# Layer 0 of a four-layer graph network: the next graph's preparation at earlier steps, and its split parts stacked apart

**Profiler page.** How to read it: one execution, slowest core, us unless ns; L and a number is a source line. 1 busy time by engine, 2 the same in 40 slices (tenths; PEclk the granted TensorE clock), 3 DMA queues, 4 the chain that set the end, 5 groups by cost and what they waited for, 6 DMA issues and landing times. The chain is left out here.

```text
span 2095.8 us, 36839 instructions
## 1 busy us (share of the span) xinstructions
PE 1662.8 (79%) x13620; PEld 1056.3 (50%) x13620; DVE 1600.5 (76%) x2710; ACT 1339.4 (64%) x1751; POOL 124.7 (6%) x130
## 2 busy tenths in 40 slices
PE   2888877888778657799998976777877657999997
PEld 1333333433334336677776765556655553455544
DVE  3676867878778855788888999898898856766674
ACT  2665645656556448676677798898888834455453
POOL 0000100101100010000000000000000000000000
PEclk7988989899999859899999988889998879999999
DMA  7545263352533231111111111122211211000000
GB/s 208 131 101 122 64 145 86 93 134 69 134 93 102 69 114 42 41 42 44 48 41 52 41 68 66 62 63 72 70 64 62 71 56 40 11 11 20 10 11 20
DMA packets 74923, 146.51 MB, mean 70 GB/s; under 512 B 11937, under 2 KB 34722, under 8 KB 74754
## 3 DMA queue, kind: packets, MB, share of 16 engines
q1 hardware_dynamic: 74754, 144.23, 24.4%
HBM read 101.85 MB, written 8.78 MB: 53 GB/s over the span
## 5 line engine op out<-in xcount | busy, mean ns | idle before, releaser
L1068 ACT ACTIVATE g<-s_all,steep_d 128x1024 fp8e4<-128x1024 f32 x608 | 642.4, 1136 | 39.6 <-DMA s_all<-s_rows 18.4
L1003 PE MATMUL acc<-parts,g 128*128 128x102 bf16 (+1 forms) x6144 | 414.1, 228 | 29.3 <-DVE sums L1159 21.7
L1003 PEld LDWEIGHTS acc<-parts,g 128*128 128x128 fp8e4 x6144 | 398.2, 99 | 62.3 <-issue 45.6
L985 PE MATMUL post<-parts,edge 128*128 128x396 bf16 (+1 forms) x1024 | 232.4, 383 | 86.4 <-DVE base L1167 86.4
L561 ACT ACTIVATE e<-s_ps 128x1024 f32<-128x1024 f32 x256 | 248.6, 1023 | 24.8 <-PE s_ps L420 18.3
L1152 DVE TENSOR_TENSOR g<-g,edge 128x1024 int32<-128x1024 int32 x192 | 228.0, 1219 | 34.6 <-ACT g L1068 34.6
L706 DVE SCALAR_TENSOR_TENSOR e<-e,bound 128x1024 f32<-128x1024 f32 x160 | 188.8, 1214 | 34.6 <-ACT e L561 33.5
L416 PE MATMUL s_ps<-qs,ks 128*128 128x512 f32 x512 | 200.6, 503 | 9.9 <-issue 8.0
L432 PE MATMUL sum_ps<-e,pick 128*32 128x256 f32 x2048 | 144.5, 402 | 71.7 <-DVE e L703 42.5
L985 PEld LDWEIGHTS post<-parts,edge 128*128 128x128 fp8e4 x1024 | 101.8, 102 | 193.4 <-issue 107.9
L567 ACT ACTIVATE chunk<-ctx_ps 128x512 f32<-128x512 f32 x128 | 76.4, 597 | 178.6 <-PE ctx_ps L441 178.6
(11 more groups left out here) (158 smaller groups left out, 2117.1 us busy)
## 6 DMA issues: line engine op xcount, KB each, us to landing
s_all<-s_rows SPq DMA_DIRECT2D x96, 512.0 KB, 3.6
inv_all<-inv_rows SPq DMA_DIRECT2D x256, 128.0 KB, 2.9
qs<-split SPq DMA_DIRECT2D x128, 128.0 KB, 3.1
ks<-split SPq DMA_DIRECT2D x128, 128.0 KB, 2.4
x<-in_x SPq DMA_DIRECT2D x8, 512.0 KB, 6.8
inv_rows<-inv SPq DMA_DIRECT2D x32, 128.0 KB, 1.7
adj_in<-in_adj SPq DMA_DIRECT2D x8, 512.0 KB, 4.3
out_x<-x SPq DMA_DIRECT2D x8, 512.0 KB, 3.2
```

Source lines behind the costliest of these rows:

```text
L985: ins = pe.matmul(self.post[:, it % 2, 0:H * 3 * W1].rearrange("p (h k c) -> p h k c", h=H, k=3), self.c.edge[:, jt, it * P:(it + 1) * P], ...
L1003: ins = pe.matmul(self.acc[:, bank, o:o + self.NS], self.g[:, h % RING, jt, it * P:(it + 1) * P], self.upper[par][:, jt, h, :, :].rearrang ...
L1068: act.activation(self.g[:, h % RING, jt, :], self.s_all[:, h % 2, :], ACT.Relu, bias=self.steep_d[par][:, jt, h:h + 1], scale=STEEP, satur ...
```

**Starting point.**

| | us |
|---|---|
| time, median of 3 runs | 2105.55 (2104.94 to 2108.16) |
| profiled execution, its own time | 2097.68 |
| profiled execution, span | 2095.8 |
| PE busy | 1662.8 (79%) |
| DVE busy | 1600.5 (76%) |
| ACT busy | 1339.4 (64%) |
| scores of layer 0: first and last start | 50.2 and 708.1 |

**Computes.**

```python
h = jnp.maximum(_layernorm(x, axis=-1), 0.0)
x = x + _L0_gnn_ref(h, adj, ...)
...
def _L0_gnn_ref(x, adj_matrix, Wq, bq, Wk, bk, Wv, bv, Wo, bo, gamma, beta):
    q = (x @ Wq.T + bq).reshape(B, N, H, Dh).transpose(0, 2, 1, 3)
    ...                                      # k and v alike
    scores = einsum('bhnd,bhjcd->bhnjc', q, kc) / sqrt(Dh)
    scores = clip(scores, -10.0, 10.0)
    scores = where(mask == 0, -10.0, scores)
    attn = softmax(scores, axis=-1)
    ctx = einsum('bhnjc,bhjcd->bhnd', attn, vc)
    ...
    out = ctx @ Wo.T + bo
    out = out + x
    out = (out - mu) * rsqrt(var + EPS) * gamma + beta
    return out
```

**Patch.** The copies of the upper and of the lower part get semaphores of their own; the steps of the next graph's preparation come about three steps earlier (turn 4 to 2, q 7 to 4, v 12 to 6, k 9 to 8, v now ahead of k), the output of half 0 moves into its own stage (step 14), that of half 1 to step 11, and the input norm's statistics are taken for two graphs ahead. The diff, cut to its core:

```diff
-    STACK = 16 * COPIES * H
+    STACK = 16 * (COPIES // 2) * H
-    FIRST_HALF, SECOND_HALF = (7, 9, 11, 13), (15, 1, 4, 6)
+    FIRST_HALF, SECOND_HALF = (7, 9, 11, 13), (15, 1, 3, 6)
 # SP
+            def stack(n, dst, part, copies, computed, stacked):
+                sp.wait_ge(computed, n + 1)
+                for copy in copies:
                     for h in range(H):
+                        sp.dma_start(dst[copy * DH:(copy + 1) * DH, h, :].bitcast(F32),
+                                     split[h * DH:(h + 1) * DH, part, :].bitcast(F32)).then_inc(stacked, 16)
+            def stack_q_hi(n, par):
+                stack(n, qs[par], 0, (0, 1), q_hi, q_hi_stacked)
+            def stack_q_lo(n, par):
+                stack(n, qs[par], 1, (2, 3), q_split, q_lo_stacked)
+            def stack_k_hi(n, par):
+                stack(n, ks[par], 0, (0, 2), k_hi, k_hi_stacked)
+            def stack_k_lo(n, par):
+                stack(n, ks[par], 1, (1, 3), k_split, k_lo_stacked)
...
-                inverses(b, 0, 0)
+                if more:
+                    wait_apart(c, sp, s_ready, 32 * b + 64)
+                    inverses(b, 0, 0, lambda: stack_q_hi(b + 1, 1 - par))
+                    stack_q_lo(b + 1, 1 - par)
+                else:
+                    inverses(b, 0, 0)
                 inverses(b, 0, 1)
                 if more:
-                    wait_apart(c, sp, s_ready, 32 * b + 64)
-                    stack_q(b + 1, 1 - par)
-                    stack_k(b + 1, 1 - par)
+                    stack_k_hi(b + 1, 1 - par)
+                    stack_k_lo(b + 1, 1 - par)
                 inverses(b, 1, 0)
 # POOL, stage
-                if more:
-                    nm.pool_rstd(pool, b + 1)
                 if not first:
                     rstd_out(b - 1, 0)
+                if not (isinstance(b, int) and b >= B - 2):
+                    pool.wait_ge(nm.h_ready, nm.upto(b + 1))
+                    nm.pool_rstd(pool, b + 2)
+                if not first:
                     rstd_out(b - 1, 1)
 # PE, stage
-                    if not first and i == 1:
-                        output(b - 1, 0)
...
+                    if more:
+                        if i == 2:
+                            turn(n, 1 - par)
+                        elif i == 4:
+                            q(n)
+                        elif i == 6:
+                            pe.wait_ge(q_split, n + 1)
+                            vv(n)
+                        elif i == 8:
+                            pe.wait_ge(v_ready, n + 1)
+                            k(n)
+                    if i == 11 and not first:
+                        if more:
+                            pe.wait_ge(k_split, n + 1)
+                        output(b - 1, 1)
+                    elif i == 14:
+                        ...
+                        output(b, 0)
 # ACT: which semaphore frees the upper part of split
             def q(n):
-                high(n, q_projected, bq, q_hi, k_stacked, STACK * (n + 1))
+                high(n, q_projected, bq, q_hi, k_hi_stacked, STACK * (n + 1))
             def k(n):
-                high(n, k_projected, bk, k_hi, q_stacked, STACK * (n + 1))
+                high(n, k_projected, bk, k_hi, q_hi_stacked, STACK * (n + 1))
 # ACT, stage: normed(b - 2, 1) at 0 -> normed(b - 1, 1) at 13; normed(b - 1, 0) 4 -> 1;
 #             act_h 3 -> 0, h_t 6 -> 3, q 8 -> 5, k 11 -> 9, v_out 13 -> 7
 # DVE
-            def low(n, hi_done, bias, done):
+            def low(n, hi_done, bias, done, free):
                 dve.wait_ge(hi_done, n + 1)
+                dve.wait_ge(free, STACK * (n + 1))
 # DVE, stage: residual half 0: (b - 1) at 2 -> (b) at 15; half 1: 14 -> 12;
 #             update half 0: 5 -> 2; half 1: (b - 2) at 1 -> (b - 1) at 14;
 #             low of q 8 -> 5, of k 11 -> 10; statistics (b + 1) at 0, 1 -> (b + 2) at 4, 5;
 #             x + beta out of update to step 7
 # DVE, prepare: low of q after bounds(0); low of k after bounds(1), raise_bounds and
 #               the statistics of graph 1
```

More of the change, by code:

```diff
@@ L240, in layer0 @@
         nm = Norm(c, 0, aux)
-        q_projected, q_hi, q_split, q_stacked = (c.sem(f"q_{k}") for k in ("projected", "hi", "split", "stacked"))
-        k_projected, k_hi, k_split, k_stacked = (c.sem(f"k_{k}") for k in ("projected", "hi", "split", "stacked"))
+        q_projected, q_hi, q_split, q_hi_stacked, q_lo_stacked = (
+            c.sem(f"q_{k}") for k in ("projected", "hi", "split", "hi_stacked", "lo_stacked"))
+        k_projected, k_hi, k_split, k_hi_stacked, k_lo_stacked = (
+            c.sem(f"k_{k}") for k in ("projected", "hi", "split", "hi_stacked", "lo_stacked"))
         v_projected, v_ready, late_ready = c.sem("v_projected"), c.sem("v_ready"), c.sem("late_ready")
@@ L283, in _, with inverses @@
             load_x(1, x_loaded[1])
-            def stack(n, par, dst, parts, split_done, stacked):
-                sp.wait_ge(split_done, n + 1)
-                for copy in range(COPIES):
+            def stack(n, dst, part, copies, computed, stacked):
+                sp.wait_ge(computed, n + 1)
+                for copy in copies:
                     for h in range(H):
[L289 to L296, removed]
-            def prepare(n, par):
-                stack_q(n, par)
-                stack_k(n, par)
-            def inverses(b, half, group):
+                        sp.dma_start(dst[copy * DH:(copy + 1) * DH, h, :].bitcast(F32),
[8 more added lines that the diff above has]
+                stack(n, ks[par], 1, (1, 3), k_split, k_lo_stacked)
+            def prepare(n, par):
+                stack_q_hi(n, par)
+                stack_q_lo(n, par)
+                stack_k_hi(n, par)
+                stack_k_lo(n, par)
+            def inverses(b, half, group, between=lambda: None):
                 m = 2 * b + half
@@ L308, in inverses @@
                 for p in (2 * group, 2 * group + 1):
+                    if p % 2:
+                        between()
                     wait_apart(c, sp, pair_weighed, 4 * m + p + 3)
@@ L355, in prepare @@
                 pool.partition_all_reduce(norm[:, :], square[:, :], P, RADD).then_inc(wa_steps, 1)
+                pool.wait_ge(nm.h_ready, nm.upto(0))
+                nm.pool_rstd(pool, 1)
             def rstd_out(b, half):
@@ L381, in _ @@
         def _(pe):
-            pe.sem_inc(v_projected, 1)
             pe.sem_inc(s_ready, 64)
@@ L396, in k @@
             def k(n):
-                pe.wait_ge(q_split, n + 1)
                 project_rows(pe, aux, wk[:, :], c.h_t).then_inc(k_projected, 1)
             def vv(n):
-                pe.wait_ge(k_split, n + 1)
                 project_nodes(pe, aux_t, c.h_t, wv[:, :]).then_inc(v_projected, 1)
@@ L458, in stacks @@
             def stacks(n):
-                pe.wait_ge(q_stacked, STACK * (n + 1))
-                pe.wait_ge(k_stacked, STACK * (n + 2))
+                pe.wait_ge(q_hi_stacked, STACK * (n + 1))
+                pe.wait_ge(q_lo_stacked, STACK * (n + 1))
+                pe.wait_ge(k_hi_stacked, STACK * (n + 2))
+                pe.wait_ge(k_lo_stacked, STACK * (n + 2))
             def stage(b, par, first, more):
@@ L479, in stage @@
                             scores(*after, hp)
-                    if not first and i == 1:
-                        if isinstance(b, int) and b == 1:
-                            pe.wait_ge(const_stored, 48)
-                        output(b - 1, 0)
[L484 to L497, removed]
+                    if more:
[4 more added lines that the diff above has]
+                        elif i == 6:
+                            pe.wait_ge(q_split, n + 1)
+                            vv(n)
[4 more added lines that the diff above has]
+                        if more:
+                            pe.wait_ge(k_split, n + 1)
+                        output(b - 1, 1)
+                    elif i == 14:
+                        if first:
+                            pe.wait_ge(const_stored, 48)
+                            pe.wait_ge(k_split, n + 1)
+                        output(b, 0)
             def tail():
@@ L501, in tail @@
                 values(B - 1, 1, STEPS - 1)
-                output(B - 1, 0)
                 output(B - 1, 1)
@@ L510, in _ @@
             act.sem_inc(chunk_copied, 1)
-            act.sem_inc(k_stacked, STACK)
+            act.sem_inc(k_hi_stacked, STACK)
+            act.sem_inc(k_lo_stacked, STACK)
             act.wait_ge(loaded, 80)
             def h_t(n):
-                act.wait_ge(v_projected, n + 1)
                 if not (isinstance(n, int) and n == 0):
@@ L525, in q @@
             def q(n):
-                high(n, q_projected, bq, q_hi, k_stacked, STACK * (n + 1))
+                high(n, q_projected, bq, q_hi, k_hi_stacked, STACK * (n + 1))
             def k(n):
-                high(n, k_projected, bk, k_hi, q_stacked, STACK * (n + 1))
```

(72 more changed lines are left out.)

**Outcome.** Run time went down by 3.5%.

| | before, us | after, us |
|---|---|---|
| time, median of 4 runs | 2105.24 (2094.33 to 2108.16) | 2026.89 (2024.42 to 2031.5) |
| profiled execution, its own time / span | 2097.68 / 2095.8 | 2026.8 / 2024.6 |
| first score, last score of layer 0 (start) | 50.2, 708.1 | 45.7, 634.4 |
| last output projection of layer 0 (start) | 731.9 | 653.6 |

The ratio is 0.9651, 95% interval 0.962 to 0.9682, which is some 73 us. The medians of the table differ by 78 us, the two profiled executions by 71 us; in later runs the kernel before had medians of 2096.9 and 2094.8 us. By the traces the gain lies in layer 0: its last output starts 731.91 - 653.55 = 78.4 us earlier. From there to the end of the span the changed kernel takes 7.2 us longer (1371.1 instead of 1363.9 us), though the change doesn't touch that part.

What follows compares the result with a forecast made beforehand. The prediction held that waits, not a full engine, bound the stages: PE and VectorE each idle some 18 to 20 us. It summed 7.2 and 6.0 us to 7 x 13.2 = 92 us, kept 62 us: 2043 us, range 2008 to 2082.

Steps and rivals of the forecast that it cites:

- the main chain: Each stage: ScalarE waits up to 8.9 us for q's sixteen copies, then PE up to 7.2 us, VectorE 7.8 us.
- The wait for q's copies vanishes: ScalarE's wait, once a stage, before writing k's upper part was to vanish: about 7.2 us a stage.
- It vanishes since ScalarE waits for the upper copies alone, four steps after they were computed: ScalarE was to wait for upper copies alone, four steps after computation instead of three; VectorE's lower part for lower copies.
- The output one step ahead of its residual: VectorE's 3.2 us stop for PE's output projection in the same step was to mostly go, as the output moves ahead.
- The inverse rows no longer wait behind k's copies: VectorE's 2.8 us stop for inverse rows, issued behind k's copies, was to mostly go as those copies move forward.
- Two thirds are kept: Of 92 us summed over 7 stages, 62 us were counted, as steps would wait elsewhere.
- The preparation of the first graph counts as nothing: First graph's preparation, where k's lower part now comes after the bounds, was counted as nothing.
- The strongest way to the other side: Queue's copies delay the weighings' inverse rows, VectorE waits some 15 us a stage: about 2118 us; slower had chance 0.08.

**Why the prediction was right, and where its steps failed.**

The forecast was 2043 us (2008 to 2082); 2026.9 us were measured, 78 us less than before by the medians (73 us by the ratio) where 62 us were forecast, two thirds of 92 us that the steps came to over seven stages. The direction and the main chain held; the reason given for one gain, the sign of another, a term counted as nothing and one left out did not. That the sum came so near is in part luck: two thirds was a round share, and among the gains it was taken of is a step that cost time.

The main cause, as measured: in the kernel before, q's copies were issued late, ScalarE and then VectorE stood still until they had landed (52.0 us of VectorE's waits in layer 0), and k's copies, late in turn, pushed the next inverse rows back (18.6 us). In the changed kernel q's copies are issued right behind q's computation, in the middle of the first group's inverse rows, and q and k are four steps apart: over the stages of layer 0 the first wait is 0.3 us, the second 3.6 us. With the queue's old order put back into the changed kernel the time was 2108.9 us, 1.0052 of the kernel before run beside it: all was lost. With only k's copies held back, so that the inverse rows stood behind them again, the ratio was 0.9771 instead of 0.9651: 25 us, and 18 us by the medians.

- *The wait for q's copies vanishes, 7.2 us a stage.* It did vanish. But alone it isn't worth 7 x 7.2 = 50 us: the kernel before with a tile of its own for k's parts, which has no such wait, gained 37 us (ratio 0.9825), as VectorE's waits for the inverse rows grew from 18.6 to 37.8 us.
- *It vanishes since ScalarE waits for the upper copies alone, four steps after they were computed.* The first half of this step failed. With the waits for all copies put back into the changed kernel the ratio was 0.9675 instead of 0.9651; that is 5 us, and the intervals overlap. The trace puts that loss at the start, where the first score came at 50.6 us instead of 45.7 us. In the stages it is the place in the queue that counts, as the run with the old order shows; the prediction named q's earlier place only as a risk to the inverse rows. What the four steps do by themselves was not tried. In the kernel before, the same semaphores alone did bring 32 us (0.9846): there q's copies were late, and the semaphores cut ScalarE's wait for them from 60.2 to 28.2 us.
- *The output one step ahead of its residual saves 3.2 us a stage.* This step had the wrong sign. The wait went (23.6 to 4.4 us), but not by that distance: with half 1's residual put back into the step of its output VectorE waited 0.5 us a stage there, and the kernel took 2007.3 us (ratio 0.9589), 13 us less than the change by the ratios. By the order of VectorE's work it is the weighing ahead of the residual in the output's new step that covers the wait; this was not tried alone. The later residual made ScalarE wait 3.8 us a stage, 26.1 us in all, for the norm that follows it. The prediction named this place, one step between residual and norm instead of two, and counted it only within a third of the gain held back.
- *The inverse rows no longer wait behind k's copies, 2.8 us a stage, 7 x 2.8 = 20 us.* Right in mechanism and about in size: 18 to 25 us by the run with k's copies held back. The price is larger than the wait of before, as VectorE comes earlier and so would wait longer: 5.3 us a stage in that run.
- *Two thirds are kept.* Between the first and the last score 69.2 us were gained, three quarters of the 92 us summed. Most of the rest went to other waits, as the prediction had it: VectorE's for ScalarE's exponentials grew by 16.6 us.
- *The preparation of the first graph counts as nothing.* It gave 4.5 us: the upper copies start before the lower part is computed. The end of the layer, not in the sum, gave 4.7 us by the traces. These two account for 9 of the 16 us by which the forecast fell short of the 78.4 us in layer 0; the other 7 are the larger share kept between the scores.
- *The strongest way to the other side, q's copies delaying the inverse rows.* It didn't come: VectorE's waits for those rows are 3.6 us in all of layer 0.

The Trainium skill, page "DMA: Bandwidth & Descriptors", section "Anatomy of one DMA — SWDGE (gpsimd) path" (on DMAs that GpSimd issues), says that the DMA engines themselves wait on no semaphore: "any semaphore wait happens on the issuing sequencer before dispatch". The trace agrees as to the sequencer, for SP's queue: with the old order put back q's upper part was ready at 331.0 us and its first copy was issued at 350.9 us, when SP had come past its waits for an inverse.

What stays open: the parts don't add up, since each wait that is taken away uncovers the next; the distance between q and k, the move of half 0's output into its own stage and the shorter end of the layer were not tried alone, nor was the early place in the queue without the earlier steps.

**What to carry to other kernels.**

Where one queue issues the transfers of several streams in a fixed order, its place for a transfer is part of the schedule: move the issue together with the computation, or the earlier steps may gain nothing, as here. A wait at the end of a chain is priced by running the kernel without it, not by its row, since the wait next in line grows (18.6 to 37.8 us here). Before two steps are set further apart to spare one engine a wait, count what the consumer's own consumers have left: the distance that spared VectorE half a microsecond cost ScalarE 3.8 us.

**What the runs showed that was not expected.**

A wait can cost PE a second time. In the changed kernel, after 4.28 us of waiting for VectorE, the same sixteen sums took 1.93 us instead of 1.07 us (timeline of PE):

```profile
321.49 1.07 PE L451 MATMUL sum_ps<-e,pick 128*32 128x256 f32 x16
...
332.49 1.93 PE L451 MATMUL sum_ps<-e,pick 128*32 128x256 f32 x16 [4.28 <-DVE e L732]
```

The clock granted to PE was 1.00 of full speed at the first (321.4 to 322.6 us) and 0.51 at the second (332.4 to 334.4 us): the two levels of its clock, 2.4 and 1.2 GHz. Over layer 0 the mean granted clock rose, and PE's busy time for the same work fell. In these lines the figure ahead of the first (x...) is PE's busy time and the one ahead of the last two is the clock; first before, then after:

```profile
0.00:735.00 735.00, 565.77 (x4302) 268.16 (x4303) 540.58 (x793) 404.72 (x546) 56.11 (x64) 0.90 0.45 111
```

```profile
0.00:657.00 657.00, 542.68 (x4303) 258.06 (x4304) 544.14 (x793) 404.90 (x546) 59.95 (x64) 0.94 0.50 124
```

PE needed 23.1 us less for the same 4302 or 4303 matmuls, at a mean clock of 0.94 instead of 0.90; VectorE's work stayed (540.6 and 544.1 us). How much of the 78 us comes by this was not isolated; that the clock rose because waits went is likely, but not shown.

Behind layer 0, where the kernels do the same, it went the other way (again before, then after):

```profile
735.00:2105.00 1370.00, 1097.00 (x9320) 788.10 (x9319) 1059.96 (x1917) 934.64 (x1205) 68.63 (x66) 0.91 0.14 48
```

```profile
657.00:2027.00 1370.00, 1107.80 (x9319) 798.22 (x9317) 1059.79 (x1917) 934.69 (x1205) 66.26 (x66) 0.89 0.14 48
```

PE needed 10.8 us more there, at 0.89 instead of 0.91, and the program lost 7.2 us of what layer 0 had gained. So a gain read in one layer's trace is not yet a gain of the whole time. Why the clock was lower there stays open.
